# Two last stages of a graph network run as one merged stage, with a 512-column aggregation and routed weights fetched per tile

## The chip, the cores and the metric

One core of a Trainium2 chip runs the kernel. The metric is the device time of one execution in microseconds (us).

## What is computed

The input `x` holds 8 graphs of 1024 nodes with 128 features, and `adj` a 1024 x 1024 float32 adjacency matrix for each graph. Four layers are added to `x` one after the other, each behind a layer norm: a graph layer with an MLP, a top-2-of-8 expert layer, a second graph layer, and a last layer in which each block of 128 nodes uses one of 16 routed experts. The last two are what matters here.

```
# second graph layer, per graph
xn = layernorm(layernorm(x)) * gamma + beta
s_out, s_in = rsqrt(adj.sum(1)), rsqrt(adj.sum(2))
L = eye - s_out[:, None] * adj * s_in[None, :]
x = x + softplus(xn @ W_self + (L @ xn) @ W_neigh)
# last layer, per tile of 128 nodes; e = route_id[tile]
z = layernorm(x)
h = relu(z @ Wi.T + bi)
for l in (0, 1):
    h = relu(h @ (Ws[l] + Wr[l, e].T) + bs[l] + br[l, e] + h)
x = x + h @ Wo.T + bo
```

## The kernel before

A tile is 128 nodes; there are `T` = 64, `TB` = 8 in a graph. All of `x` stays in on-chip memory. The kernel has four stages: A (first graph layer), B (expert layer, whose rows are scattered to and stored in DRAM), C (second graph layer, with the gather of the expert results in front) and D (last layer). Every engine runs its own program. A stage is a software pipeline written by hand: `lagged` counts steps, and `tile(k)` inside it is the tile that is k steps behind, so what an engine does in one step belongs to several tiles. The order on each engine is the order of the code; semaphores (`wait_ge`, `then_inc`) hold engines to each other. Matrices here are float32 in C and D; one float32 matmul stands in the trace as two passes, each with its own weight load, and a float32 transpose as one.

Stage C, lines 833 to 1083. GpSimd (`stage_c_pool`) issues two indirect gathers (L933) for each tile; a graph's 16 gathers go to one of two buffers `yg`. VectorE adds them to `x` with the router's weights (L971), takes the layer norm (L980 to L999; GpSimd raises to the power -0.5 in L919), and ScalarE scales the result by `s_in` into `xsC` (L1034, eight instructions a graph). That front of graph g is done in the steps before TensorE starts on graph g at lag `MAIN` = 16. TensorE then takes, per tile, eight matmuls of an adjacency block (the stationary operand) with `xsC` (L1065), two transposes (L1072, L1073) and two matmuls with the weights `wsn` (L1082, L1083); ScalarE moves results from PSUM between them (L1024, L1039). The softplus is Abs, Exp, Ln on ScalarE (L1046, L1049, L1052) once a graph, 1024 columns wide, and VectorE adds it to `x` (L1005, L1010). Adjacency blocks come by one DMA of 512 KB a tile on SyncE's queue (L882) as soon as the tile two graphs earlier has been used.

Stage D, lines 1086 to 1208, has lag 7. Per tile VectorE takes statistics and normalizes (L1112, L1124, L1128), TensorE transposes (L1177) and multiplies by `wi` (L1182), by two effective weight matrices (L1194) and by `wo` (L1204, bias L1205), ScalarE moves results and applies Relu (L1155, L1166), and VectorE adds the output to `x` (L1132). The effective weights of a tile are the routed ones, picked from all 16 experts in on-chip memory, plus the shared ones (L1119). All routed weights, 8 MB, are loaded into the two adjacency buffers at the end of C by 16 DMAs (L1100). So D starts its tiles when C's last graph is nearly over: `D_START = T + MAIN + 1`. The output leaves in four DMAs of 1 MB (L1105).

```
D_START = T + MAIN + 1
...
for m in range(TB):
    mm = M.matmul(ps[:, t.s % 2, 0:D], adjT[:, 1 - par, i, m * P:(m + 1) * P], xsC[:, par, m],
                  start=(m == 0), stop=(m == TB - 1))
```

Of the kernel before, what the change touches and what calls it, by code (L numbers as in the profile page):

```python
# [61 lines left out]
UD = 16  # L62
# [47 lines left out]
def build(nc, inp, out):  # L110
    with ExitStack() as ctx:
# [26 lines left out]
        ew_f = sb("ew_f", [P, E, HE])  # L138
# [3 lines left out]
        ew1 = sb("ew1", [P, E * 2, HE], F16)  # L142
        ew2 = sb("ew2", [P, E, 2 * HB * D], F16)
        eb1 = sb("eb1", [P, E * HB])
        eb2 = sb("eb2", [P, E, D])
# [29 lines left out]
        def carver(start=0):  # L175
            at = [start]

            def carve(shape, dt=F32):
                n = 1
                for k in shape:  # L180
                    n *= k
                words = (n * mybir.dt.size(dt) + 3) // 4
                a = work[:, at[0]:at[0] + words]
                at[0] += words
                assert at[0] <= WORK, at[0]
# [26 lines left out]
        s_aggf = sem("s_aggf")  # L212
# [27 lines left out]
        c_q = sem("c_q")  # L240
# [10 lines left out]
        c_abs = sem("c_abs")  # L251
# [23 lines left out]
        r_zero = sem("r_zero")  # L275
# [35 lines left out]
        b_gelu = sem("b_gelu")  # L311
# [48 lines left out]
        tables = sb("tables", [P, 1640])  # L360
        at_t = [0]

        def wt(shape, dt=F32):
            n = 1
            for k in shape:
                n *= k
            a = tables[:, at_t[0]:at_t[0] + n]
            at_t[0] += n
            assert at_t[0] <= 1640, at_t[0]
            if dt != F32:  # L370
                a = a.bitcast(dt)
            names = " ".join("abcd"[:len(shape)])
            return a.rearrange(f"p ({names}) -> p {names}", **dict(zip("abcd", shape)))
# [11 lines left out]
        at_over = at_t[0]  # L385
        hit2 = wt([TPS[0], 2, E])
        at_t[0] = at_over
        over = wt([NTS[0], E])
        part = wt([NTS[0], E])
# [9 lines left out]
            (gcol[:, 0:2], "gcol"), (ew_f[:].rearrange("p e h -> p (e h)"), "ew1"), (eb1[:], "eb1"),  # L399
# [10 lines left out]
            (ew_f[:].rearrange("p e h -> p (e h)"), "ew2"), (eb2[:].rearrange("p e d -> p (e d)"), "eb2"),  # L410
# [222 lines left out]
        def expert_weights_dve(dve):  # L633
# [82 lines left out]
        def stage_b_sp(sp):  # L716
            for j in range(NT + STORE_LAG):
                if j < NT:
# [15 lines left out]
                    if j % ADJ_EVERY == 0 and 0 <= i < TB:  # L734
# [3 lines left out]
                        sp.dma_start(adjT[:, 1, i], in_ap["adjT"][0, :, i]).then_inc(c_adj[1], 16)  # L738
# [100 lines left out]
        xnC = wc([2, TB, D])  # L839
        xsC = wc([2, TB, D])  # L840
        soft = wc([TB, D])
        qC = wc([2, D])
        YG_AT = 5 * TB * D + 2 * D
        wc = carver(YG_AT)
        yg = wc([2, TB, 2, D])
        gexp = wc([T])
        qxT = wc([2, 2 * D])
        bnC = wc([TB, 6])
        mvC = wc([TB, 2])
        rsC = wc([TB])  # L850
        places = wc([2, TB, 2], U32)
        gden = wc([T])
        HALF = TB // 2
        FRONT, MAIN = TB, 2 * TB
        LAG_C = MAIN + 15

        D_START = T + MAIN + 1
        D_BEGUN = T + LAG_C - D_START

        def begin_d(eng, emit_d):  # L860
            return lambda step: emit_d(eng, at_step(step - D_START, T)) if step >= D_START else None

# [11 lines left out]
        def stage_c_sp_loop(sp):  # L874

            b_is_over(sp, 1)
            for i in range(TB):
                sp.dma_start(adjT[:, 0, i], in_ap["adjT"][1, :, i]).then_inc(c_adj[0], 16)
            for g in range(2, B):
                for i in range(TB):  # L880
                    sp.wait_ge(c_agg, (g - 2) * TB + i + 1)
                    sp.dma_start(adjT[:, 1 - g % 2, i], in_ap["adjT"][g, :, i]).then_inc(c_adj[1 - g % 2], 16)  # L882
# [24 lines left out]
        def stage_c_pool(pool):  # L907
# [27 lines left out]
            lagged(emit, T, LAG_C, following=begin_d(pool, emit_d_pool))  # L935
# [23 lines left out]
        def emit_c_dve(tile):  # L959
                V, dve = nc.vector, nc.vector  # L960
                if t := tile(FRONT):
                    par, i = t.s // TB, t.s % TB
                    tiles = [t.n - i + k for k in range(TB)]
                    if i in (0, 2):
                        h = i // 2
                        dve.wait_ge(c_gath[par][h], graph_loads(t) * (2 * HALF * 16))
# [581 lines left out]
```

## Time and profile before

| what | value |
|---|---|
| median of 3 runs (lowest, highest) | 946.77 us (943.19, 947.68) |
| profiled execution: time, span | 944.93 us, 943.1 us |
| TensorE matmul busy | 852.9 us, 90% |
| VectorE busy | 641.2 us, 68% |
| ScalarE busy | 574.7 us, 61% |
| GpSimd busy | 487.6 us, 52% |
| mean granted TensorE clock | 0.963 |
| stage C on TensorE | about 544 to 732 us |
| stage D on TensorE | about 733 to 938.5 us |

Time is the execution's device time; the span is from the first to the last recorded instruction or transfer and is 1.8 us shorter here. Busy is the time in which an engine had at least one instruction running. The granted clock is a share of TensorE's full 2.4 GHz. An engine that is idle may still be what sets the pace of another, which is why the waits and the timeline are read beside the busy times.

### The profile page before, as it was taken

To read this page: it belongs to the slowest core of one execution; us is meant where nothing else is said; L and a number is where in the kernel's file an instruction comes from. 1 tells how busy PE (TensorE), PEld (TensorE's weight loads), DVE (VectorE), ACT (ScalarE), POOL (GpSimd) and SP (SyncE) were. 2 spreads that over 40 slices of the span, in tenths; PEclk is the share of its full clock that TensorE was granted. 3 is DMA by queue.
4 is the path that set the end of the run, shared out by engine and by line. 5 is a ranking of instruction groups with operands and counts; after the bars stand their busy time and mean duration, and the time that the engine had idled before them with its cause. 6 is when DMAs were issued, how large, how long until landed. Compare 5 with 4: busy or idle time off the path is not lost.

```text
span 943.1 us, 24522 instructions
## 1 busy us (share of the span) xinstructions
PE 852.9 (90%) x7496; PEld 732.4 (78%) x7496; DVE 641.2 (68%) x2225; ACT 574.7 (61%) x1304; POOL 487.6 (52%) x710
## 2 busy tenths in 40 slices
PE   1999998999999987899599788888889899999997
PEld 1777876778778765677477588888889799999997
DVE  7557888777887776787377945555562766666663
ACT  1746775766777655566367515555556766666664
POOL 3324787887887565692006677777740422222220
PEclk9979999999999997999799998999989899999999
DMA  8640614235051235778778589867866001010001
GB/s 355 268 180 1 269 46 183 98 136 207 26 219 32 79 113 167 206 236 247 227 211 235 154 306 297 245 206 221 242 182 204 25 2 46 2 46 2 30 19 46
DMA packets 90027, 141.86 MB, mean 150 GB/s; under 512 B 9896, under 2 KB 72872, under 8 KB 87851
## 3 DMA queue, kind: packets, MB, share of 16 engines
q1 hardware_dynamic: 81706, 123.50, 38.9%
q0 software_dynamic: 8192, 16.79, 6.2%
q8 instruction: 63, 1.03, 0.5%
q14 instruction: 66, 0.53, 0.2%
HBM read 104.87 MB, written 29.36 MB: 142 GB/s over the span
## 4 chain that ended last, share of the span: by engine, by line
PE 67%; POOL 11%; DVE 10%; issue 7%; ACT 2%; DMA 2%; SPq 1%; DVEq 0%; ACTq 0%; POOLq 0%
PE ps L1194 12%; PE ps L1457 11%; POOL work L933 9%; PE ps L1479 5%; PE ps L776 5%; PE ps L792 5%; PE ps L1467 4%; PE ps L1473 3%; PE ps L1182 3%; PE ps L1204 3%; PE ps L1065 3%; PE ps L764 2%; PE ps L1468 2%; PE ps L1177 2%; POOL work L919 1%
## 5 line engine op out<-in xcount | busy, mean ns | idle before, releaser
L533 POOL DMA_INDIRECT expert_rows<-work x128 | 134.9, 1054 | 46.7 <-issue 29.6
L933 POOL DMA_INDIRECT work<-expert_out,work x128 | 132.9, 1038 | 43.7 <-issue 37.0
L1457 PE MATMUL ps<-work,adjT 128*128 128x129 f32 x1024 | 131.6, 282 | 20.0 <-DVE work L1328 20.0
L1457 PEld LDWEIGHTS ps<-work,adjT 128*128 128x128 f32 x1024 | 122.6, 195 | 19.9 <-issue 19.9
L1119 DVE TENSOR_TENSOR work<-adjT,ws 128x512 f32<-128x512 f32 x128 | 88.4, 692 | 61.5 <-PE ps L1194 60.9
L1065 PE MATMUL ps<-work,adjT 128*128 128x128 f32 x1024 | 129.9, 282 | 0.0
L1194 PE MATMUL ps<-work 128*128 128x128 f32 x1024 | 126.7, 277 | 0.0
L1065 PEld LDWEIGHTS ps<-work,adjT 128*128 128x128 f32 x1024 | 124.9, 199 | 0.0
L1194 PEld LDWEIGHTS ps<-work 128*128 128x128 f32 x1024 | 121.2, 194 | 0.1
L1166 ACT ACTIVATE work<-ps,btab 128x128 f32<-128x128 f32 x256 | 80.1, 363 | 44.7 <-PE ps L1194 42.0
L1143 POOL TENSOR_SCALAR work<-work 128x1 f32<-128x1 f32 x64 | 15.2, 238 | 159.1 <-DVE work L1124 116.2
L804 ACT ACTIVATE adjT<-ps,eb 128x512 f32<-128x512 f32 x92 | 58.2, 683 | 56.9 <-PE ps L776 56.5
L792 PEld LDWEIGHTS ps<-work,adjT 128*128 128x128 f16 x1104 | 67.5, 100 | 15.6 <-issue 5.6
L971 DVE SCALAR_TENSOR_TENSOR x<-work,gw,x 128x128 f32<-128x128 f32 x128 | 36.6, 348 | 58.3 <-DMA work<-expert_out,work 57.8
L776 PE MATMUL ps<-adjT,ew 128*128 128x512 f16 x276 | 70.5, 394 | 5.7 <-issue 5.3
L1412 ACT ACTIVATE work<-adjT 128x1024 bf16<-128x1024 f32 x64 | 66.8, 1043 | 14.2 <-DMA adjT<-in_adjT 14.2
L792 PE MATMUL ps<-work,adjT 128*128 128x128 f16 x1104 | 71.3, 223 | 4.2 <-issue 4.2
L1339 DVE SCALAR_TENSOR_TENSOR work<-work,epsx,ps 128x128 f32<-128x128 f32 (+1 forms) x128 | 38.7, 344 | 50.8 <-PE ps L1457 50.8
L1479 PE MATMUL ps<-w,work 128*128 128x128 f32 x512 | 70.0, 281 | 1.1 <-DVE x L1332 1.1
L1024 ACT ACTIVATE work<-ps,s_out_neg 128x128 f32<-128x128 f32 x64 | 23.2, 363 | 77.6 <-PE ps L1065 77.6
L1407 ACT ACTIVATE work<-work 128x512 f32<-128x512 f32 x64 | 40.4, 631 | 44.9 <-DVE work L1323 44.9
L1479 PEld LDWEIGHTS ps<-w,work 128*128 128x128 f32 x512 | 64.5, 198 | 1.3 <-issue 1.3
(191 smaller groups left out, 1814.5 us busy)
## 6 DMA issues: line engine op xcount, KB each, us to landing
adjT<-in_adjT SPq DMA_DIRECT2D x8, 4096.0 KB, 14.1
adjT<-in_adjT SPq DMA_DIRECT2D x64, 512.0 KB
adjT<-expert_rows SPq DMA_DIRECT2D x46, 256.0 KB
expert_out<-work SPq DMA_DIRECT2D x46, 256.0 KB, 3.5
adjT<-in_wr SPq DMA_DIRECT2D x16, 512.0 KB, 3.6
work<-ew SPq DMA_DIRECT2D x46, 128.0 KB
expert_rows<-work SPq DMA_DIRECT2D x18, 256.0 KB, 2.3
out<-x SPq DMA_DIRECT2D x4, 1024.0 KB, 3.9
```

The source lines that it names most:

```text
L533: G.indirect_dma_start(xs_rows, bass.IndirectOffsetOnAxis(slot[:, ring, k, i:i + 1], 0), zhl[:, ring, i, :], None).then_inc(r_scat[phase(t ...
L776: mm = M.matmul(ps[:, 1 + 2 * (t.n % 2) + c, 0:TS], ew1[:, bass.ds(e * 2 + w, 1), c * P:(c + 1) * P].rearrange("p a b -> p (a b)"), zTb[:, ...
L792: mm = M.matmul(ps[:, 5 + t.n % 2, s * D:(s + 1) * D], hhl[:, t.n % 3, a, c * TS + s * P:c * TS + (s + 1) * P], w2t[:, t.n % W2R, k * D:(k ...
L804: ge = S.activation(hT[:, t.n % 2, c], ps[:, 1 + 2 * (t.n % 2) + c, 0:TS], ACT.Gelu, bias=eb1[:, bass.ds(e * HB + c, 1)], scale=1.0 / WSCALE)
L933: G.indirect_dma_start(yg[:, par, i, k, :], None, y_rows[q], bass.IndirectOffsetOnAxis(places[:, par, i, k:k + 1], 0)).then_inc(c_gath[par ...
L1065: mm = M.matmul(ps[:, t.s % 2, 0:D], adjT[:, 1 - par, i, m * P:(m + 1) * P], xsC[:, par, m], start=(m == 0), stop=(m == TB - 1))
L1119: V.tensor_tensor(weff[l][:, t.s % 2], wrv[l][:, bass.ds(e, 1)].rearrange("p a c h -> p (a c) h"), ws[:, l * HB:(l + 1) * HB], ALU.add).th ...
L1166: ins = S.activation(hD[l][:, t.s % 2, c * P:(c + 1) * P], src, ACT.Relu, bias=bias)
L1194: mm = M.matmul(ps[:, 2 + 2 * l + t.s % 2, c * P:(c + 1) * P], weff[l][:, t.s % 2, k, c * P:(c + 1) * P], hD[l][:, t.s % 2, k * P:(k + 1) ...
L1412: S.activation(junk_n.rearrange("p (a b) -> p a b", b=P), adjT[:, p, :, i * P:(i + 1) * P], ACT.Identity, accum_out=dout[:, t.n:t.n + 1]). ...
L1457: mm = M.matmul(ps[:, t.s % 2, 0:D + 1], adjT[:, p, i, m * P:(m + 1) * P], xn[:, p * TB + m, :], start=(m == 0), stop=(m == TB - 1))
L1479: M.matmul(ps[:, 6, 0:D], sT[:, t.s % 2, c * P:(c + 1) * P], w2[:, c, :], start=(c == 0), stop=False)
```

## The change

C and D become one loop, `merged`, in which every engine does D's part and C's part of a step in turn. `D_START` is now `LAG_C + 1` = 29: D's first tile enters 29 steps behind C's first, when the first half graph's softplus has been added. TensorE does D's part first.

The aggregation is turned round: `xsC` is the stationary operand and the adjacency is the moving one, 512 columns (half a graph) at a time, two such matmuls in each step. The result comes out transposed in one PSUM bank (`C_AGG`), and VectorE multiplies it by `s_out`, which has been spread over the partitions by DMA through DRAM (`s_rows`, `sB`), into `aggTs`. The per-tile transposes of the aggregate fall away with ScalarE's copies L1024 and L1039; `xnC` is transposed four tiles at once in two steps of each graph, and ScalarE copies each four (`xnT`). Softplus and its addition now run on half graphs of 512 columns, so Exp and Ln each come twice a graph. Two matmuls with `wsn` per tile remain, at lag `MAIN + 5`.

The routed weights of one tile, both layers, 512 KB, come by a DMA of their own into a ring `wr` of `WRR` = 4; the address is read from `route` by SyncE. Before it issues the DMA of tile n, SyncE waits until TensorE has done layer 1 of tile n-4. VectorE adds the shared weights in place. PSUM banks of D are single now (`D_H`, `D_O`), and bank 7 is shared by D's transposes and C's (`D_TR`, `C_TR`). The output leaves in eight DMAs of 512 KB. Space for the ring comes from the expert weights of stage B (`espace`). Some semaphores that stood beside others are dropped.

```diff
-        D_START = T + MAIN + 1
+        C_AGG, C_TR, C_O0, C_O1 = 0, 7, 2, 3
+        D_TR, D_O, D_H = 7, 1, (4, 5, 6)
+        LAG_C = MAIN + 12
+        D_START = LAG_C + 1
+        LAST = D_START + T + LAG_D
...
+            for step in range(MAIN, LAST + 1):
+                tile, d = at_step(step, T), d_tile(step)
+                if (t := tile(MAIN + 5)) and t.g + 2 < B:
+                    i = t.n % TB
+                    if i % HALF == 0:
+                        sp.wait_ge(c_agg, halves_of(t.g) + i // HALF + 1)
+                    sp.dma_start(adjT[:, slot_of(t.g), i], in_ap["adjT"][t.g + 2, :, i]).then_inc(c_adj[slot_of(t.g)][i // HALF], 16)
...
+                if t := d(1):
+                    at_least(sp, d_h[L1], t.n - (WRR - 1))
+                    e = sp.value_load(route[0:1, t.n:t.n + 1], min_val=0, max_val=E1 - 1)
+                    sp.dma_start(wr[:, t.n % WRR], in_ap["wr"][:, :, bass.ds(e, 1)].rearrange("p l a h -> p l (a h)")).then_inc(d_wr[t.n % WRR], 16)
...
+                V.tensor_tensor(aggTs[:, h], ps[:, C_AGG], sB[:, t.g % 2, h * HALF * D:(h + 1) * HALF * D], ALU.mult).then_inc(c_scale, 1)
...
+        def emit_cd_act(step):
+            emit_front_act(at_step(step, T))
+            emit_d_act(d_tile(step))
+            emit_soft_act(at_step(step, T))
...
-                    for m in range(TB):
-                        mm = M.matmul(ps[:, t.s % 2, 0:D], adjT[:, 1 - par, i, m * P:(m + 1) * P], xsC[:, par, m],
-                                      start=(m == 0), stop=(m == TB - 1))
+                for m in (2 * j, 2 * j + 1):
+                    mm = M.matmul(agg, xsC[:, par, m], adjT[:, slot_of(t.g), h * HALF:(h + 1) * HALF, m * P:(m + 1) * P],
+                                  start=(m == 0), stop=(m == TB - 1))
...
+            if (t := tile(FRONT)) and t.n % TB >= 6:
+                h = t.n % TB - 6
+                pe.wait_ge(c_xn, t.g + 1)
...
+                at_least(pe, c_tc, halves_of(t.g) + h)
+                at_least(pe, d_zt, d_transposes_until(t.n + FRONT))
+                for k in range(HALF):
+                    mm = M.transpose(ps[:, C_TR, k * P:(k + 1) * P], xnC[:, h * HALF + k], ident[:])
+                mm.then_inc(c_tr, 1)
...
+        def emit_cd_pe(step):
+            emit_d_pe(d_tile(step))
+            emit_c_pe(at_step(step, T))
...
+                    at_least(pe, d_r[l + 1], t.n)
...
+                if l == 0 and (t := tile(2)):
+                    pe.wait_ge(d_z, t.n + 1)
+                    at_least(pe, d_zt, t.n)
+                    at_least(pe, c_tc, c_transposes_before(t.n + 2 + D_START))
+                    M.transpose(ps[:, D_TR, 0:P], zD[:, t.s % 2], ident[:]).then_inc(d_tr, 1)
```

On TensorE, one tile of C and one step of D stood like this before, C's in the middle of stage C and D's in the middle of stage D, far apart in the program (names ahead of the arrow are written, behind it read; `xN` counts equal instructions).

```order
L1065 MATMUL ps<-work,adjT 128x128 [waits c_adj1,c_q,c_xs]
L1065 MATMUL ps<-work,adjT 128x128 x7
L1072 MATMUL ps<-ident,work 128x128 [waits c_tc,c_q]
L1073 MATMUL ps<-ident,work 128x128
L1082 MATMUL ps<-wsn,work 128x128 [waits c_tc]
L1083 MATMUL ps<-wsn,work 128x128
```

```order
L1177 MATMUL ps<-ident,work 128x128 [waits d_zt,d_z]
L1182 MATMUL ps<-work,wi 128x128 [waits d_r0,d_zt]
L1182 MATMUL ps<-work,wi 128x128
L1194 MATMUL ps<-work 128x128 [waits d_r1,d_r0,d_weff0]
L1194 MATMUL ps<-work 128x128 x3
L1194 MATMUL ps<-work 128x128 [waits d_r2,d_r1,d_weff1]
L1194 MATMUL ps<-work 128x128 x3
L1204 MATMUL ps<-wo,work 128x128 [waits d_x,d_r2]
L1204 MATMUL ps<-wo,work 128x128
L1205 MATMUL ps<-rows,ones 128x128
```

In the changed kernel a step in the middle of the merged stage holds both. The rows begin inside D's layer 0 (L1258) of the second of the two steps of a graph that also transpose `xnC` (L1182). Lines are those of the changed kernel; L1265 is D's transpose, L1271 and L1272 its output, L1156 the aggregation, L1172 and L1173 the matmuls with `wsn`.

```order
L1258 MATMUL ps<-tables,espace 128x128 x3
L1265 MATMUL ps<-ident,espace 128x128 [waits c_tc,d_zt,d_z]
L1258 MATMUL ps<-tables,espace 128x128 [waits d_r2,d_r1,d_weff1]
L1258 MATMUL ps<-tables,espace 128x128 x3
L1271 MATMUL ps<-wo,tables 128x128 [waits d_x,d_r2]
L1271 MATMUL ps<-wo,tables 128x128
L1272 MATMUL ps<-rows,ones 128x128
L1156 MATMUL ps<-adjT,work 128x512 x2
L1172 MATMUL ps<-wsn,work 128x128
L1173 MATMUL ps<-wsn,work 128x128
L1182 MATMUL ps<-ident,work 128x128 [waits d_zt,c_tc,c_xn]
L1182 MATMUL ps<-ident,work 128x128 x3
```

D's transpose has moved behind layer 0 (L1258), waits for `c_tc` too, and eight 128-column matmuls with the adjacency have become two of 512 columns.

On SyncE's queue the adjacency loads, the routed weights and the output stood one behind the other.

```order
L878 DMA adjT<-in_adjT 128x1024 [waits b_store12,b_store11,b_store10]
L878 DMA adjT<-in_adjT 128x1024 x7
L882 DMA adjT<-in_adjT 128x1024 [waits c_agg] x48
L1100 DMA adjT<-in_wr 128x1024 [waits c_agg] x16
L1105 DMA out<-x 128x2048 [waits d_x] x4
```

Now they alternate, and each fetch of routed weights (L932) waits for `d_h2`, here in the middle of the merged stage, with the output of one graph (L935) between them.

```order
L932 DMA espace<-in_wr 128x2x512
L925 DMA adjT<-in_adjT 128x1024
L931 TENSOR_LOAD route [waits d_h2]
L931 ISA x2
L932 ISA
L932 DMA espace<-in_wr 128x2x512
L935 DMA out<-x 128x1024 [waits d_x]
L931 TENSOR_LOAD route [waits d_h2]
L931 ISA x2
L932 ISA
L932 DMA espace<-in_wr 128x2x512
```

The 16 loads of all experts are gone; 64 fetches of one tile's weights stand between the 48 adjacency loads.

## Rows read from the trace of the kernel before

**Rows 1.** The two stages by window: us, busy us per engine (instructions), granted clock, DMA share, GB/s

```profile
544.00:732.00 188.00, 166.47 (x1411) 164.63 (x1410) 98.63 (x355) 94.56 (x219) 117.55 (x125) 0.94 0.77 238
760.00:920.00 160.00, 160.00 (x1347) 150.47 (x1347) 108.77 (x312) 109.79 (x362) 41.06 (x104) 1.00 0.06 22
```

**Rows 2.** Waits of the second graph stage: who <- for whom: us in total, times, longest

```profile
DVE x L971 <- DMA work<-expert_out,work: 57.8, 13, 8.8
PE ps L1082 <- ACT work L1039: 21.5, 7, 6.1
```

**Rows 3.** Timeline of GpSimd, third graph's gathers: start us, us, engine, line, operation

```profile
552.62 0.21 POOL L929 COPY work<-back 128x16 uint32<-128x16 uint32 x1
...
575.73 0.94 POOL L933 DMA_INDIRECT work<-expert_out,work  x1 [0.30 <-issue]
...
585.29 1.67 POOL L919 TENSOR_TENSOR work<-work,mhalf 128x8 f32<-128x8 f32 x1
```

**Rows 4.** Timelines of VectorE, ScalarE and TensorE, third graph

```profile
580.38 2.31 DVE L971 SCALAR_TENSOR_TENSOR x<-work,gw,x 128x128 f32<-128x128 f32 x8 [5.28 <-DMA work<-expert_out,work]
...
587.07 2.24 DVE L999 SCALAR_TENSOR_TENSOR work<-work,lng 128x128 f32<-128x128 f32 x8 [0.61 <-POOL work L919]
...
589.35 2.44 ACT L1034 ACTIVATE work<-work,s_in 128x128 f32<-128x128 f32 x8 [0.57 <-DVE work L999]
...
592.10 0.49 PE L1082 MATMUL ps<-wsn,work 128*128 128x128 f32 x2 [1.49 <-ACT work L1039]
```

**Rows 5.** Timeline of one tile of the second graph stage

```profile
551.01 1.95 PE L1065 MATMUL ps<-work,adjT 128*128 128x128 f32 x16
...
552.80 0.27 PE L1072 MATMUL ps<-ident,work 128*128 128x128 f32 x1
...
553.00 0.37 ACT L1024 ACTIVATE work<-ps,s_out_neg 128x128 f32<-128x128 f32 x1 [1.82 <-PE ps L1065]
...
553.02 0.39 PE L1082 MATMUL ps<-wsn,work 128*128 128x128 f32 x2
...
553.47 1.95 PE L1065 MATMUL ps<-work,adjT 128*128 128x128 f32 x16
```

**Rows 6.** Timeline of the last stage: the same transpose of two tiles in turn

```profile
800.02 0.33 PE L1177 MATMUL ps<-ident,work 128*128 128x128 f32 x1
...
803.11 0.33 PE L1177 MATMUL ps<-ident,work 128*128 128x128 f32 x1
```

**Rows 7.** Timeline of a bfloat16 matmul and its reader; one line of one-column matmuls

```profile
251.35 0.38 PE L1468 MATMUL ps<-rows,ones 3*128 3x512 bf16 x1
...
251.77 0.60 ACT L1417 ACTIVATE work<-ps 128x512 f32<-128x512 f32 x1 [0.79 <-PE ps L1468]
...
L1436 PE MATMUL ps<-gcol,ew_f x32: 249/251/354, 57.7 to 61.7; 128*128 128x1 f32 x32
```

**Rows 8.** Groups of instructions, 560 to 945 us: busy us, mean ns, idle before

```profile
L1119 DVE TENSOR_TENSOR work<-adjT,ws 128x512 f32<-128x512 f32 x128 | 88.4, 692 | 61.5 <-PE ps L1194 60.9 <-issue 0.5
L1166 ACT ACTIVATE work<-ps,btab 128x128 f32<-128x128 f32 x256 | 80.1, 363 | 44.7 <-PE ps L1194 42.0 <-PE ps L1205 2.4
...
L1049 ACT ACT_TABLE_LOAD x8 | 10.3, 1283 | 0.1
```

**Rows 9.** DMA view of 544 to 732 us: queues, then an issue's us to landing

```profile
q1 hardware_dynamic: 11035, 37.70, 62.4%
q0 software_dynamic: 3328, 6.82, 14.0%
...
adjT<-in_wr SPq DMA_DIRECT2D x16, 512.0 KB, 3.6
```

**Rows 10.** Timeline of the end

```profile
938.31 0.22 PE L1205 MATMUL ps<-rows,ones 3*128 3x128 bf16 x1
938.57 0.29 DVE L1132 TENSOR_TENSOR x<-x,ps 128x128 f32<-128x128 f32 x1 [0.79 <-PE ps L1205]
938.88 0.33 SPq L1105 DMA_DIRECT2D out<-x  x1
```

More of the change, by code:

```diff
@@ L173, in build, with carver @@
         work = sb("work", [P, WORK])
-        def carver(start=0):
+        EWORDS = 7168
+        espace = sb("espace", [P, EWORDS])
+        def carver(start=0, space=work, size=WORK):
             at = [start]
@@ L872, in begin_c, with d_tile @@
             return following
[L874 to L882, printed above, removed]
+        def d_tile(step):
+            return at_step(step - D_START, T)
         def b_is_over(eng, q):
@@ L934, in emit @@
                                              bass.IndirectOffsetOnAxis(places[:, par, i, k:k + 1], 0)).then_inc(c_gath[par][i // HALF], 16)
-            lagged(emit, T, LAG_C, following=begin_d(pool, emit_d_pool))
+            for step in range(LAST):
+                emit_d_pool(pool, d_tile(step))
+                emit(at_step(step, T))
         def prepare_c_dve():
@@ new lines, in emit_c_dve @@
+            if (t := tile(MAIN + 11)) and t.n % HALF == 0:
+                half = t.n // HALF
+                h = half % 2
+                dve.wait_ge(c_ln, half + 1)
+                V.scalar_tensor_tensor(soft[:, h], ps[:, C_O0 + h], 0.0, soft[:, h], ALU.max, ALU.add).then_inc(c_sp, 1)
+            if (t := tile(MAIN + 12)) and t.n % HALF == 0:
+                half = t.n // HALF
+                dve.wait_ge(c_sp, half + 1)
+                xg = x[:, t.n:t.n + HALF, :].rearrange("p t d -> p (t d)")
+                V.tensor_tensor(xg, xg, soft[:, half % 2], ALU.add).then_inc(c_x, 1)
@@ L1012, in prepare_c_act, with emit_begun_dve, emit_cd_dve @@
+        def emit_begun_dve(tile):
+            emit_c_dve(tile)
+            emit_front_dve(tile)
+        def emit_cd_dve(step):
+            emit_c_dve(at_step(step, T))
+            emit_d_dve(d_tile(step))
+            emit_front_dve(at_step(step, T))
         def prepare_c_act():
@@ new lines, in emit_soft_act @@
+        def emit_soft_act(tile):
+            S, act = nc.scalar, nc.scalar
+            if (t := tile(MAIN + 9)) and t.n % HALF == 0:
+                half = t.n // HALF
+                h = half % 2
+                act.wait_ge(c_pre, t.n + HALF)
+                at_least(act, c_x, half - 1)
+                S.activation(soft[:, h], ps[:, C_O0 + h], ACT.Abs).then_inc(c_exp, 1)
+                act.wait_ge(c_exp, 2 * half + 1)
+                S.activation(soft[:, h], soft[:, h], ACT.Exp, scale=-1.0).then_inc(c_exp, 1)
+            if (t := tile(MAIN + 10)) and t.n % HALF == 0:
+                half = t.n // HALF
+                act.wait_ge(c_exp, 2 * half + 2)
+                S.activation(soft[:, half % 2], soft[:, half % 2], ACT.Ln, bias=1.0).then_inc(c_ln, 1)
@@ L1205, in emit_d_pe, with merged @@
                 M.matmul(o, ones[0:3, :], rows[:, H0 + D:H0 + 2 * D], start=False, stop=True).then_inc(d_o, 1)
-        def stage_d_pe(pe):
-            lagged(lambda tile: emit_d_pe(pe, tile), T, LAG_D, begun=D_BEGUN)
+        def merged(emit_cd):
+            for step in range(C_BEGUN, LAST):
+                emit_cd(step)
         @block.sync
```

451 lines of the change are left out of this document (217 added, 234 removed).

## The prediction

> **What bounds the kernel now.** I first read the two last stages by window, since a share over the whole span mixes them [rows 1]. In the last stage, D, TensorE is busy in all 160.00 of 160 us: it is the bound, and each tile costs it 3.09 us [rows 6]. In the second graph stage, C, it is busy 166.47 of 188 us, and it need not be: its tile takes 2.46 us when nothing holds it [rows 5], so 64 tiles are 157 us of work. The view of waits names who is late: VectorE waited 57.8 us for gathered expert rows, and TensorE 21.5 us behind ScalarE's L1039 [rows 2]. GpSimd's timeline shows why. The places for graph 2 (counting from 0) are copied at 552.62, the last of its gathers is issued at 575.73 [rows 3], and the rows land before 580.38. So gathers pass at one graph in about 23 us while TensorE needs 8 x 2.46 = 19.7. VectorE, GpSimd and ScalarE then work in turn, and `xsC` of graph 2 is ready at 589.35 + 2.44 = 591.8 [rows 4]; TensorE goes on at 592.1. ScalarE is in program order, so its copy L1039 stood behind L1034: the wait named L1039 is a wait for the front.
>
> **The remaining work before.** From 592.1 to the span's end at 943.1 are 351 us. Of these 48 x 2.46 + 64 x 3.09 = 316 are TensorE's work, and 35 are gather waits, the passage from C to D, and the drain. That is the largest gain possible without less work. The merge hides gathers by giving TensorE 8 x 5.36 us of work a graph.
>
> **The aggregation.** Before, a tile has 16 float32 passes of 128 columns (551.01 to 552.80, 0.112 each), two transposes to 553.02 (0.11 each) and four passes with `wsn` to 553.47 (0.45) [rows 5]. Now two wide matmuls are four passes of 512 columns. No float32 pass as wide stands in the trace, so I bound it. Above: four narrow ones, 0.448, with nothing gained. Below: one column a cycle at 2.4 GHz, 0.213. A wait tells them apart. ScalarE starts 0.42 after the start of a bfloat16 matmul of 512 columns [rows 7], of which 0.213 is the columns, leaving 0.21. The last narrow float32 pass starts at 551.01 + 15 x 0.112 = 552.69 and ScalarE at 553.00 [rows 5]: 0.31 less 0.21 is 0.10 for 128 columns, two cycles a column. I take 0.427, or 1.71 a tile. Transposes fall from two to one a tile.
>
> A pass with one column took (61.7 - 57.7)/31 = 0.129 us [rows 7], so a narrow pass may be held by its weight load as well. The Trainium skill (TensorE: Matmul & The Clock Gate, LDWEIGHTS) gives a load of 128 columns 107 ns, and its section on weight-path modes gives float32 no fast load; the 0.129 agrees in kind. This matters only for the rival below.
>
> **A step in the merged stage** on TensorE is 3.09 (D) + 1.71 + 0.45 + 0.11 = 5.36 us, 42.9 a graph. Does anything else take longer? At 3.09 a tile, the 160 us of D are 51.8 tiles, so VectorE's D part is 108.77/51.8 = 2.1 and ScalarE's 2.12; C costs them 98.63/8 = 12.3 and 94.56/8 = 11.8 a graph [rows 1]. VectorE comes to 29 us a graph. ScalarE loses L1024 and L1039, gains two copies of 512 columns (0.60 each, the nearest is L1417 [rows 7]) and two table loads of 1.28 [rows 8]: about 28. GpSimd has 24 for gathers and 8 x 41.06/51.8 = 6.3 for D: 30. All are under 42.9. The merge then costs nothing on average; only crowded steps can cost.
>
> **The crowded step.** ScalarE does the front first, then D, then softplus. In steps whose number is 5 modulo 8 it has finished D at about 3.7 us after TensorE's start (Relu of layer 2 waits for the matmuls that end at 2.4), then Abs 0.6, table load 1.28, Exp 0.6: 6.2. In step 6 come eight scalings, 2.44 [rows 4], D 2.12, table load and Ln 1.9; in step 7 the copy of four transposes, 0.6: it ends at 13.3. TensorE starts step 7 at 5.25 + 5.68 = 10.9 (a step with four transposes is 0.44 longer) and reaches D's transpose, which waits for that copy, 1.35 later at 12.3. I charge 1.1, with the semaphore 1.2 us, for graphs 3 to 7: 6 us. Bounds: none if ScalarE runs ahead, 15 if it is late in both halves. Behind that transpose stand layer 1, the output and C's part, and VectorE waits for the output.
>
> **The fill.** Graphs 0 and 1 stay bound by the front: D's first tile enters only at step 29. Up to `xsC` of graph 2 things stand as before, except that VectorE now has three instructions of 512 columns between its gather sums and L999. At L1119's 0.69 [rows 8], with D's first statistics, that is 2.5, less 0.61 it waited anyway [rows 4]: 1.9 late. Step 31 also ends with a copy and four transposes that wait for it, 0.6 + 0.4. TensorE starts step 32 at 591.8 + 1.9 + 1.0 = 594.7.
>
> **The sum.** From there: aggregation 48 x 1.71 = 82.1, `wsn` for 53 tiles (five are behind) 23.9, 40 transposes 4.4, D 64 x 3.09 = 197.8: 308.2. With 6 for the crowded steps and 1 for a lower clock after the wait, TensorE ends at 909.9. Before, VectorE's last add starts 0.26 after the last matmul and the output of 1 MB leaves from 938.88 to 943.1, 4.2 us [rows 10]. Half of it is spared: the DMA queue moved 37.70 MB in 62.4% of 188 us [rows 9], 321 GB/s, so 1.6. The span ends at 909.9 + 0.6 + 2.6 = 913.1, 30.0 earlier. The profiled run took 944.93, so 914.9; the median stood 1.8 above it: **917 us**.
>
> **Transfers.** Routed weights go from 8 to 33.5 MB. A graph moves 4.19 of these, 4.19 of adjacency, 0.52 of factors and 1.05 gathered. At 321 GB/s, and 6.82/(0.140 x 188 us) = 259 GB/s for the gathers [rows 9], that is 31.8 of 42.9 us, a share of 0.74, like C's 0.77 [rows 1]. The cover for the cost of nothing is the ring. The fetch for tile n+4 may start 2.4 into a step, and layer 0 wants it 0.45 into the third step after: 3 x 5.36 - 1.9 = 14.2 us, less about 2 for the issue and VectorE's adds, leaves 12.2 for landing; when D runs alone 5.4. One such DMA took 3.6 [rows 9].
>
> **Rivals.** (1) The hand-overs are tighter than I see: D's PSUM banks are single, and each engine interleaves two stages. For it: in every step each engine now waits for the others in two stages. Against: in D, ScalarE is busy 69% and TensorE never idle [rows 1]. At 0.2 to 0.4 us in 48 steps it costs 10 to 19: 927 to 936. (2) The slower one: the fetch comes late. Queued behind adjacency and gathers it lands in more than 12.2 us, and the step becomes (landing + 3.9)/3. It eats the 30 us when each of 48 steps grows by 0.62, a landing of 14.0; at 16 the step is 6.63 and the time 978. For it: the share of 0.74, and that SyncE's queue is in order; against: 3.6 us measured, though in the same stage. (3) The narrow pass is held by its weight load and the wide one runs a column a cycle: 48 x 0.85 = 41 us less, 876. For it, the one-column pass; against, the 0.10 us. The same page of the Trainium skill (Back-to-back issue gap) says that load and matmul together set the spacing, 81 ns at 128 columns and 131 at 512, which speaks for this rival; the 0.112 a pass here is neither.
>
> **How the numbers follow.** The forecast, 905 to 925: 0.64. Rival 1, up to 940: 0.19. Rival 2: 0.10. Rival 3: 0.04. Smaller gains of other causes: 0.03. The range 900 to 938 leaves out most of rivals 2 and 3 and the end of 1. A difference under 0.5%, 4.7 us, could not be told from none here: faster means below 942.0, slower above 951.5. Rival 2 gives slower 0.08; 0.05 is for within.
>
> **What would show it.** In the changed profile: TensorE busy in all but some 7 us after the third graph starts at about 595; a wide pass at 0.43; steps of 5.3 to 5.7, D's transpose waiting about 1.2 once a graph for ScalarE's copy of 512 columns; VectorE with no long wait for gathers there. Wrong: waits of VectorE for `wr` transfers, a wide pass at 0.21, or many waits of TensorE under 0.5 us.

## The result and the profile after

The changed kernel took **935.53 us** (median of 4 runs, 934.03 to 937.47) against 946.38 us for the kernel before on the same chip (4 runs): a ratio of 0.9898, interval 0.9868 to 0.9928, so some 10 us faster. The forecast was 917 us, 30 us less than before. The time lies near the upper end of the range of 900 to 938. The direction held, and so did the mechanism inside the merged stretch; two thirds of the gain did not come.

The changed profile by window, the long merged stretch and a stretch of the last layer alone; the columns are those of [rows 1]:

```profile
615.00:860.00 245.00, 242.01 (x1559) 190.38 (x1558) 162.16 (x536) 156.67 (x423) 130.67 (x171) 1.00 0.63 208
904.00:920.00 16.00, 16.00 (x134) 14.98 (x132) 10.29 (x29) 9.81 (x34) 3.83 (x10) 1.00 0.57 160
```

TensorE is busy in 242 of 245 us; in C it was 166 of 188 [rows 1]. Nothing else is near its limit. VectorE's longest waits there name no transfer; a fetch of routed weights lands in 4.2 us (adjacency 5.9), and the adds that use them waited 4.9 us in the whole run. The rival of the late fetch is out. The page's groups and issues:

```profile
L1204 DVE TENSOR_TENSOR espace<-espace,ws 128x512 f32<-128x512 f32 x128 | 82.0, 681 | 4.9 <-DMA espace<-in_wr 4.9
...
adjT<-in_adjT SPq DMA_DIRECT2D x64, 512.0 KB, 5.9
espace<-in_wr SPq DMA_DIRECT2D x64, 512.0 KB, 4.2
```

One whole step of TensorE's timeline (start, us, engine, line), from one use of `wi` to the next, answers to [rows 5, 6]:

```profile
719.97 0.61 PE L1248 MATMUL ps<-espace,wi 128*128 128x128 f32 x4
720.41 1.06 PE L1258 MATMUL ps<-tables,espace 128*128 128x128 f32 x8
721.31 0.27 PE L1265 MATMUL ps<-ident,espace 128*128 128x128 f32 x1
721.41 1.06 PE L1258 MATMUL ps<-tables,espace 128*128 128x128 f32 x8
722.31 0.61 PE L1271 MATMUL ps<-wo,tables 128*128 128x128 f32 x4
722.85 0.22 PE L1272 MATMUL ps<-rows,ones 3*128 3x128 bf16 x1
723.00 1.99 PE L1156 MATMUL ps<-adjT,work 128*128 128x512 f32 x4
724.83 0.38 PE L1172 MATMUL ps<-wsn,work 128*128 128x128 f32 x2
725.05 0.39 PE L1173 MATMUL ps<-wsn,work 128*128 128x128 f32 x2
725.27 0.61 PE L1248 MATMUL ps<-espace,wi 128*128 128x128 f32 x4
```

A step without transposes is 5.30 us where 5.25 was worked out (3.09 + 1.71 + 0.45). Read start to start: the four wide passes take 1.83 here with the tail of the 3-row matmul ahead of them, and 0.43 each when one follows another. The crowded step exists as well. TensorE's waits from 615 to 860 us, and then from 862 us on, when the aggregation ends:

```profile
PE ps L1265 <- ACT work L1103: 3.0, 5, 0.8
```

```profile
PE ps L1271 <- DVE x L1193: 3.0, 3, 1.2
PE ps L1248 <- ACT tables L1239: 1.2, 1, 1.2
PE ps L1258 <- ACT tables L1239: 1.1, 3, 0.5
```

In the merged stretch D's transpose (L1265) waits for the copy L1103 in one step of a graph: that step is 6.39 to 6.82 us long, where its like without the wait takes 5.74.

Where the time went is told by three marks: TensorE's first wide pass, its first use of `wi` (step 32), the end of the span.

| profiled execution | first pass of C | to step 32 | to the end | span |
|---|---|---|---|---|
| forecast | 544.1 | 50.6 | 318.4 | 913.1 |
| changed kernel | 552.1 | 57.5 | 326.1 | 935.7 |
| changed kernel again (x5) | 549.5 | 56.6 | 326.8 | 933.0 |

So three parts missed, by 5 to 8, by 6 to 7 and by 8 us. The middle one is in this timeline of the changed kernel:

```profile
583.67 1.07 POOL L983 DMA_INDIRECT work<-expert_out,work  x1 [0.30 <-issue]
...
590.39 2.32 DVE L1048 SCALAR_TENSOR_TENSOR x<-work,gw,x 128x128 f32<-128x128 f32 x8 [4.38 <-DMA work<-expert_out,work]
594.53 0.66 DVE L1024 TENSOR_TENSOR work<-ps,espace 128x512 f32<-128x512 f32 x1
595.10 2.22 POOL L969 TENSOR_TENSOR work<-work,mhalf 128x8 f32<-128x8 f32 x1
595.34 3.19 PE L1156 MATMUL ps<-adjT,work 128*128 128x512 f32 x4 [4.10 <-DVE work L1024]
598.34 2.19 DVE L1077 SCALAR_TENSOR_TENSOR work<-work,lng 128x128 f32<-128x128 f32 x8
599.42 0.60 ACT L1121 ACTIVATE work<-ps 128x512 f32<-128x512 f32 x1 [10.15 <-PE ps L1173]
601.33 0.63 ACT L1123 ACTIVATE work<-work 128x512 f32<-128x512 f32 x1
601.87 2.43 ACT L1111 ACTIVATE work<-work,s_in 128x128 f32<-128x128 f32 x8
604.32 1.28 ACT L1127 ACT_TABLE_LOAD   x1
605.61 0.63 ACT L1127 ACTIVATE work<-work 128x512 f32<-128x512 f32 x1
606.15 0.57 ACT L1103 COPY work<-ps 128x512 f32<-128x512 f32 x1
606.86 0.30 PE L1265 MATMUL ps<-ident,espace 128*128 128x128 f32 x1 [2.68 <-ACT work L1103]
606.99 1.88 PE L1156 MATMUL ps<-adjT,work 128*128 128x512 f32 x4
```

Read it backwards. TensorE must do step 31 before step 32, and D's transpose in it waits for the copy L1103. That copy stands on ScalarE behind the eight scalings L1111 and the logarithm L1127. The scalings stand behind the exponential, which waited for TensorE's L1173; and that waited for VectorE's scaling L1024, which stands behind the gather sums L1048, and these wait for transfers: the last gather of graph 2 is issued at 583.67 and its sum starts at 590.39.

### The profile page after: what moved, and what is told of

Read it like the earlier page. It is cut to its first block, busy times and chain, and to the rows that moved or that the text cites. A ratio compares the mean times of both kernels' runs of the same rounds, so it can differ in the third digit from the quotient of the medians.

```text
span 935.7 us, 22518 instructions
## 1 busy us (share of the span) xinstructions
PE 839.3 (90%) x6665; PEld 654.7 (70%) x6665; DVE 644.4 (69%) x2258; ACT 561.0 (60%) x1232; POOL 509.3 (54%) x710
## 4 chain that ended last, share of the span: by engine, by line
PE 72%; DVE 10%; issue 6%; ACT 4%; POOL 3%; DMA 3%; SPq 1%; ACTq 1%; DVEq 0%; POOLq 0%
PE ps L1520 11%; PE ps L1258 11%; PE ps L1156 9%; PE ps L1542 6%; PE ps L779 5%; PE ps L795 5%; PE ps L1530 4%; PE ps L1536 4%; PE ps L1271 3%; PE ps L1248 3%; POOL work L983 2%; PE ps L767 2%; PE ps L1531 2%; DMA work<-expert_out,work 1%; PE ps L1172 1%
## 5 line engine op out<-in xcount | busy, mean ns | idle before, releaser
L1156 PE MATMUL ps<-adjT,work 128*128 128x512 f32 x256 | 128.3, 627 | 15.6 <-DVE work L1024 15.6
L1520 PEld LDWEIGHTS ps<-work,adjT 128*128 128x128 f32 x1024 | 124.7, 198 | 21.2 <-issue 21.2
L1258 PE MATMUL ps<-tables,espace 128*128 128x128 f32 x1024 | 132.7, 276 | 1.1 <-ACT tables L1239 1.1
L1258 PEld LDWEIGHTS ps<-tables,espace 128*128 128x128 f32 x1024 | 124.3, 192 | 1.6 <-issue 1.5
L1239 ACT ACTIVATE tables<-ps,btab 128x128 f32<-128x128 f32 x256 | 79.5, 366 | 19.6 <-PE ps L1272 10.0
L1204 DVE TENSOR_TENSOR espace<-espace,ws 128x512 f32<-128x512 f32 x128 | 82.0, 681 | 4.9 <-DMA espace<-in_wr 4.9
L1156 PEld LDWEIGHTS ps<-adjT,work 128*128 128x128 f32 x256 | 45.1, 195 | 54.0 <-issue 51.0
L779 PE MATMUL ps<-adjT,espace 128*128 128x512 f16 x276 | 70.6, 393 | 5.4 <-issue 4.8
L1406 DVE SCALAR_TENSOR_TENSOR work<-work,epsx,ps 128x128 f32<-128x128 f32 (+1 forms) x128 | 38.6, 343 | 50.7 <-PE ps L1520 50.6
L1230 ACT COPY espace<-ps 128x128 f32<-128x128 f32 x64 | 16.8, 263 | 85.7 <-PE ps L1265 85.6
L1530 PE MATMUL ps<-w,work 128*128 128x512 f16 x192 | 52.4, 382 | 10.6 <-DVE work L1390 9.1
```

The lines of the kernel that those rows point to most:

```text
L779: mm = M.matmul(ps[:, 1 + 2 * (t.n % 2) + c, 0:TS], ew1[:, bass.ds(e * 2 + w, 1), c * P:(c + 1) * P].rearrange("p a b -> p (a b)"), zTb[:, ...
L1156: mm = M.matmul(agg, xsC[:, par, m], adjT[:, slot_of(t.g), h * HALF:(h + 1) * HALF, m * P:(m + 1) * P], start=(m == 0), stop=(m == TB - 1))
L1204: V.tensor_tensor(w, w, ws[:, l * HB:(l + 1) * HB], ALU.add).then_inc(d_weff[l], 1)
L1239: ins = S.activation(hD[l][:, t.s % 2, c * P:(c + 1) * P], ps[:, D_H[l], c * P:(c + 1) * P], ACT.Relu, bias=bias)
L1258: mm = M.matmul(ps[:, D_H[l + 1], c * P:(c + 1) * P], wr[:, t.n % WRR, l, k * HE + c * P:k * HE + (c + 1) * P], hD[l][:, t.s % 2, k * P:(k ...
L1520: mm = M.matmul(ps[:, t.s % 2, 0:D + 1], adjT[:, p, i, m * P:(m + 1) * P], xn[:, p * TB + m, :], start=(m == 0), stop=(m == TB - 1))
```

## Experiments

**Is it the first layer, or that run?** x5 is the changed kernel unaltered; x3 and x12 put back the semaphore `s_aggf`, which the change had dropped; x4 drops it in the kernel before.

```
+ ins.then_inc(s_aggf, 1)          # after the plain copy of a tile's aggregate
- dve.wait_ge(s_aggv, t.n + 1)
+ dve.wait_ge(s_aggf, t.n + 1)
```

> The changed kernel once more, unaltered. Theory: 5 of the 6.4 us by which its first graph layer ended late in the first trace were that execution's own (the granted clock stood at 0.94 there between 150 and 200 us, against 1.00 in the kernel before), so this run's layer ends at 343.5 to 345 us and the time is 931 to 935 us. Rival: the dropped semaphore costs all of it; the layer ends at 347 to 349 us again and the time is 935 to 937 us.

> The changed kernel with the semaphore s_aggf back in stage A, so that VectorE's subtraction waits for the second sum and not for the copy of din. Theory (one of the dropped semaphores makes VectorE's busiest step of each four 0.2 us longer, 14 times, and that is most of the 6.4 us by which stage A ends late): stage A 3 to 6 us shorter, time 930 to 933. Rival (stage A differs from run to run): no difference beyond 1 us.

> The base of these three once more, on their chip, so that they can be compared with it: 930.5 to 933 us. Its first graph layer should end at 342 to 345 us, as in the other kernels that have the copies' own semaphore, where those without it ended at 343.5 to 348.7.

> The kernel before with s_aggf dropped alone: the subtraction waits for the copy of din. Theory of the semaphore: 3 to 6 us slower than before, 949 to 952. Rival (stage A differs from run to run): same as before within 1 us.

x5: 934.45 us, ratio 0.9870 (0.9834 to 0.9906): the time is the theory's, the first layer's end at 347.4 the rival's. x3: 931.84 (0.9845, 0.9816 to 0.9875), as the theory had it; x12: 934.48 (0.9873, 0.9852 to 0.9894), above the 930.5 to 933 expected; x4: 948.43 (1.0027, 1.0005 to 1.0048), between its two accounts. Later pairs are x2 and x6 below (0.9876, 0.9834), x14 and x9 (0.9840, 0.9794). In all four comparisons (the changed kernel and x5 together against x3 and x12 together; x4 against the kernel before; x2 against x6; x14 against x9) the kernel with the semaphore is ahead, by 0.0025 to 0.0046 of the time: **2.4 to 4.4 us**. Of single runs, x5 and x12 don't differ; x4's interval against its base just excludes no effect. The traces point the same way. The last pass of the first layer starts at 342.3 to 345.1 us in the eight traces with it and at 343.5 to 348.7 in the eight without it, 2.7 us apart in the mean. Two of them:

```profile
L1520 PE MATMUL ps<-work,adjT x1024: 272/275/554, 21.2 to 348.7; 128*128 128x129 f32 x171
```

```profile
L1522 PE MATMUL ps<-work,adjT x1024: 272/275/554, 20.0 to 343.1; 128*128 128x129 f32 x171
```

The first is the changed kernel, the second x12. In each of the 64 steps VectorE's L1409 now starts 0.18 to 0.19 us after L1407, where the same pair stands 0.12 apart in x12, since it waits for the copy just issued. That is 4.4 us in all, the most it can cost if every step runs at VectorE's pace. Of the rest of the 6.4 us by which the first trace ends this layer late, 1.2 are a later first pass; what the remainder is, no run shows.

**What do the other parts of the change do without the merge?** In x1 D starts when C is over, all else as changed. x7 is x1 with VectorE's scaling of each graph's first half earlier.

```
- D_START = LAG_C + 1
+ D_START = T + MAIN + 1
```

```
- if (t := tile(MAIN + 4)) and t.n % HALF == 0:          # x7 only, the scaling L1024
+ if (t := tile(MAIN + 2)) and t.n % TB == 0 or (t := tile(MAIN + 4)) and t.n % TB == HALF:
```

> The changed kernel with D_START back at T + MAIN + 1: C and D one after the other, all else of the change kept. Theory (the merge pays by hiding gathers, some 20 us, since in the changed kernel TensorE is busy in nearly all of its time from 610 us on): C is paced by gathers again at about 23.5 us a graph, its last graph ends near 745 (before 732, and the start of C stands 8 later), D follows with 64 x 3.1 us, 945 to 955. Rival (the merge itself is worth nothing, the other parts gave the 11 us): 932 to 940.

> The kernel with the two stages apart (977.4 us), with VectorE's scaling of every graph's first half two steps earlier, ahead of the second pair of gather sums. Theory: the order of VectorE's work, not any engine's load, made 26 us of the second layer's graph; with it mended a graph takes 24 to 25 us, which is what GpSimd's sixteen gathers at 1.25 us and its 3 to 4 us of other work need: 962 to 969 us. Rival: the period is that of the gathers' transfers or of TensorE's wide passes, and the time stays at 973 to 978 us.

x1: **977.44 us** (1.0324, 1.0287 to 1.0361), later than either account. The marks divide the 33.1 us by which its span of 976.2 exceeds that of before: 1.5 ahead of C, 20.5 in C (545.7 to 758.2, against 544.2 to 736.2), 11.1 in D (218.0 against 206.9). In D, VectorE's adds waited 42.1 us, 55 times, from 770 to 960 us, for weights that now come tile by tile at the last layer's own pace. TensorE waited for such an add itself only once, 0.60 us, and most of its steps take 3.14 us (before 3.10). Beside that small difference, every eighth step, seven in all, takes 3.75 to 3.89 and one more 4.01, and the first five are slower than before by some 3 us in all. A graph's output is issued on SyncE's queue 2.3 us before each of those seven steps begins, ahead of the next fetch; that this makes them long is not tested. In C it is the waits of x1 that tell:

```profile
ACT work L1121 <- PE ps L1173: 88.7, 15, 13.0
...
DVE work L1029 <- ACT work L1127: 50.5, 8, 6.7
PE ps L1156 <- DVE work L1024: 43.5, 13, 11.4
```

The ring is the one of the timeline above, now once in each graph. x7 took 970.41 us (1.0253, 1.0206 to 1.0300): 7 less where 8 to 15 were expected, and between its two accounts. C is 200.7 us, 25.1 a graph and 11.8 us less than in x1 (in this execution it began 5.5 us later); the order of VectorE's work was part of it. So the merge is worth 42 us against x1, and it hides a C and a D that the rest of the change had made 31 us slower. The merge doesn't cover the first two graphs; what the slower C costs there is not measured by itself.

**What sets the start of the merged stage?** x2 does VectorE's scaling of the first halves of graphs 0 and 1 two steps earlier. x6 is x2 with `s_aggf`. x8 issues one gather a tile: it leaves out the second expert's row and adds the first one's in its place.

```
- if (t := tile(MAIN + 4)) and t.n % HALF == 0:
+ if (t := tile(MAIN + 2)) and t.n in (0, TB) or (t := tile(MAIN + 4)) and t.n % HALF == 0 and t.n not in (0, TB):
```

```
- for k in range(2):            # gathers of a tile
+ for k in range(1):
```

> VectorE's scaling of halves 0 and 2 (L1024) is emitted two steps earlier, ahead of the gather sums L1048 that wait for transfers. Theory (the fill is late because the scaling stands behind a gather wait): the waits of TensorE of 11.5 us at 559 and of 4.1 at 591 go, the third graph starts 3 to 5 us earlier, time 930 to 933 against 935.5. Rival (the front of graph 2 is late by its own chain, and TensorE's waits only hide it): same within 1 us, the wait appears elsewhere before the third graph.

> The changed kernel with both earlier edits together: the separate semaphore of the plain copies is back, and VectorE scales the first halves of graphs 0 and 1 two steps earlier. Theory: the two act in different stages and add, 3.0 and 1.4 to 3.7 us under the changed kernel: 928 to 931 us. Rival: they share the gain, since graph 2's gathers set the start of the merged stage however early the work ahead of it ends: 931 to 933 us.

> The changed kernel with eight gathers a graph in place of sixteen: the row of the second expert is not fetched, and the sums use the first expert's row twice. GpSimd then needs some 13 us a graph in place of 24. Theory: the start of the merged stage is late because graph 2's rows are gathered late; it starts at 595 to 601 us in place of 609.6, and the time is 920 to 928 us. Rival: the start is set by the order of the hand-overs among TensorE, VectorE and ScalarE, and the time is 932 to 937 us.

x2: 932.53 us (0.9876, 0.9839 to 0.9913). x6: 930.82 (0.9834, 0.9793 to 0.9875). x8: **917.58** (0.9690, 0.9647 to 0.9733), lower than expected: its step 32 starts at 591.7, where 595 to 601 was the forecast. The first two times looked like the theory, but their marks refuse it: from the first pass of C to step 32 they take 57.7 and 58.2 us, no less than the 57.5 and 56.6 without the edit. The wait only changed its name:

```profile
PE ps L1182 <- DVE work L1077: 13.6, 3, 8.8
PE ps L1265 <- ACT work L1103: 4.6, 3, 3.9
```

That is x2, and in the changed kernel the first stood at 1.2 us. With half the gathers (x8) the stretch from the first pass of C to step 32 is 42.2 us, and the rest (326.6) is unchanged. Gathers set the start of the merged stage, as the forecast had it; but behind the last norm there is a tail that gathers don't explain. From the start of L969 to step 32 are 14.5 us in the changed kernel, 14.6 in x2 and 14.9 in x8.

**Is it ScalarE's order?** x9 leaves `s_aggf` in and does four of a graph's eight scalings in step 6 and four in step 7, behind the copy. x14 is the same without `s_aggf`; x13 is x9 with x2's edit.

```
- if (t := tile(FRONT)) and t.n % TB == 6:
+ if (t := tile(FRONT)) and t.n % TB >= 6:
+     h = t.n % TB - 6
...
-     for k in range(TB):
+     for k in range(h * HALF, (h + 1) * HALF):
          ins = S.activation(xsC[:, par, k], xnC[:, k], ACT.Copy, scale=s_in[:, n0 + k:n0 + k + 1])
```

> The changed kernel with the copies' own semaphore back (931.8 us), and ScalarE's eight scalings of a graph in two lots: four in step 6 and four in step 7, behind the copy of the transposes. Theory: that copy, on which TensorE waits once a graph (6.0 us in all, 2.7 of them in the fill), stands 1.2 us earlier: 928 to 930.5 us. Rival: the copy waits for the logarithm ahead of it and not for the scalings, or the late scalings hold the aggregation: 931 to 934 us.

> The changed kernel with only the scalings in two lots, the copies' own semaphore left out as the change had it. Theory: the semaphore is worth 1 to 3 us in the first graph layer, which ends at 343.5 to 349 us here: 927.5 to 930 us. Rival: it is worth nothing that can be told: 925.5 to 927.5 us.

> The kernel with the scalings in two lots and the copies' own semaphore (926.5 us), with VectorE's scaling of the first halves of graphs 0 and 1 two steps earlier once more. Theory: earlier scaling alone paid nothing in the fill (57.7 and 58.2 us from the second graph layer's first pass to step 32, against 56.7 to 57.9 without), since TensorE then ran dry behind the late copy and came back at half clock; with the copy 1.2 us earlier that is smaller, and the fill falls from 55.8 to 54 or 55 us: 924.5 to 926 us. Rival: the fill is set by the gathers alone, 55.5 to 56.5 us, and the time stays at 926 to 928 us.

x9: **926.45 us** (0.9794, 0.9772 to 0.9816), 8.0 under its base x12 on the same chip and better than the theory's 928. x14: 929.77 (0.9840, 0.9806 to 0.9874), in the theory's range. x13: 925.61 (0.9796, 0.9761 to 0.9832), no better than x9: the time lies in the theory's range, but by luck, as its stretch to step 32 is 57.5 and not the 54 or 55 expected. The semaphore and the split are therefore worth having, the earlier scaling is not. ScalarE and TensorE of x9 at the same place:

```profile
596.06 1.26 ACT L1113 ACTIVATE work<-work,s_in 128x128 f32<-128x128 f32 x4
...
598.62 0.63 ACT L1130 ACTIVATE work<-work 128x512 f32<-128x512 f32 x1
...
599.24 0.58 ACT L1104 COPY work<-ps 128x512 f32<-128x512 f32 x1
599.72 1.28 ACT L1113 ACTIVATE work<-work,s_in 128x128 f32<-128x128 f32 x4
599.97 0.30 PE L1268 MATMUL ps<-ident,espace 128*128 128x128 f32 x1 [0.77 <-ACT work L1104]
```

TensorE waits 0.77 in place of 2.68, and in the merged stretch not at all:

```profile
615.00:860.00 245.00, 245.00 (x1588) 193.50 (x1588) 163.16 (x532) 155.46 (x426) 126.71 (x167) 1.00 0.64 208
```

**Or the shared bank?** In x10 the transpose of D no longer shares a PSUM bank with C's transposes; it goes beside D's output, in bank 1. By the Trainium skill (PSUM — Partial Sum Buffer, PSUM bank collisions raise a hardware error) two engines must not touch the same partitions of one bank at the same time. No run here shows such a collision. The transpose is therefore ordered against the output's users instead. x11 is x10 with x9's split. Both have `s_aggf`.

```
- D_TR, D_O, D_H = 7, 1, (4, 5, 6)
+ D_TR, D_O, D_H = 1, 1, (4, 5, 6)         # columns 256 to 383
- at_least(pe, c_tc, c_transposes_before(t.n + 2 + D_START))   # ahead of D's transpose
+ at_least(pe, d_x, t.n - 4)
- at_least(pe, d_zt, d_transposes_until(t.n + FRONT))          # ahead of C's transposes
+ pe.wait_ge(d_zt, min(t.n + 5, T))        # ahead of D's output
```

> The same base (931.8 us), with the transpose of the last layer's tile in the PSUM bank of that layer's output in place of the bank that it shared with the second graph layer's transposes; it waits for VectorE's last add in place of ScalarE's copy of 512 columns. Theory: the shared bank made the 6.0 us of waits, of which most go: 925 to 928.5 us. Rival: the waits move, since the second graph layer's own transposes and VectorE's add are late in the same steps: 930 to 934 us.

> Both of these edits together. Theory: with the bank apart the copy holds only the second graph layer's next transposes, and the split takes another 0.5 to 1 us: 924 to 928 us. Rival: no different from the bank alone, within 1 us.

x10: **943.06 us** (0.9962, 0.9946 to 0.9979), 8.6 slower than its base; x11: 935.62 (0.9882, 0.9862 to 0.9902). Both are worse than either account. The wait moved. TensorE's waits of x10 from 612 to 862 us, and one of them in its timeline:

```profile
PE ps L1272 <- ACT espace L1230: 6.9, 5, 1.7
PE ps L1265 <- DVE x L1193: 1.8, 3, 1.0
```

```profile
681.16 2.43 ACT L1112 ACTIVATE work<-work,s_in 128x128 f32<-128x128 f32 x8
...
683.49 0.24 ACT L1230 COPY espace<-ps 128x128 f32<-128x128 f32 x1
...
683.88 0.68 PE L1272 MATMUL ps<-wo,tables 128*128 128x128 f32 x4 [1.66 <-ACT espace L1230]
...
684.65 2.89 PE L1157 MATMUL ps<-adjT,work 128*128 128x512 f32 x4
```

The output now waits in step 6 for a copy that is queued behind the eight scalings. Splitting the scalings takes most of that wait away: in x11, over the same stretch, it is

```profile
PE ps L1274 <- ACT espace L1232: 1.0, 2, 0.5
```

But the scalings are not all of it. x11 is still 9.2 us slower than x9, which has the same split and the shared bank: steps 32 to 79 take 261.9 us in place of 254.8, and the rest 71.0 in place of 67.8. So the new order costs time by itself. TensorE's waits from 612 to 862 us explain 2.9 of those 7.1 us; the rest is open.

The marks of the other kernels, with their spans:

| kernel | first pass of C | to step 32 | to the end | span |
|---|---|---|---|---|
| x12, `s_aggf` | 546.7 | 57.4 | 326.4 | 930.6 |
| x3, `s_aggf` | 548.5 | 58.0 | 325.6 | 932.0 |
| x2, early scaling | 546.9 | 57.7 | 325.6 | 930.2 |
| x6, early scaling, `s_aggf` | 545.4 | 58.2 | 326.3 | 929.9 |
| x8, half the gathers | 549.5 | 42.2 | 326.6 | 918.3 |
| x9, split | 546.9 | 55.8 | 322.6 | 925.3 |
| x13, split, early scaling | 543.7 | 57.5 | 322.1 | 923.3 |
| x14, split, no `s_aggf` | 548.4 | 54.7 | 322.4 | 925.4 |
| x10, own bank | 552.3 | 53.4 | 340.1 | 945.8 |
| x11, own bank, split | 547.8 | 55.2 | 332.9 | 935.9 |

## Why the prediction was wrong, step by step

- **The wide pass** (0.427) is 0.43, or two cycles a column at 2.4 GHz for 512 columns. Rival 3 is out: the wide pass doesn't run a column a cycle. The wide form gains only transposes (1.83 us a tile in the step above, against 16 x 0.112 = 1.79 before).
- **The step** was right to 0.06: 5.305 in place of 5.25 without transposes, 2.6 us in 48 steps.
- **The crowded step** was charged 6 us in graphs 3 to 7 and cost 4.2, by the lengths above. Its mechanism, the copy behind the scalings and the logarithm, was right: x9 took all of it away. Steps 32 to 79 lasted 258.7 us (609.59 to 868.32). My terms give 48 x 5.25 + 10 x 0.44 + 6 + 1 = 263.4, less 4.5 for layers of D that steps 32 to 34 don't have yet: 258.9. That the two agree so well is in part luck: the plain steps are 2.6 longer, the crowded ones and the clock 2.8 shorter.
- **Transfers** never bound the merged stage. Under the cover of C's work the fetch by tile costs nothing. In x1, where it has none, VectorE's adds wait for it and D grew by 11.1 us; how much of that is the fetch's is not shown.
- **The passage to step 32 failed**: "TensorE starts step 32 at 594.7". Counted from the first pass of C it came 6 to 7 us late. In the first trace, with the 7.9 us of its later C added, there are three pieces. First, the last norm (L1077) began at 598.3 in place of 596.9. The prediction let everything up to the gather sums stand "as before". But the sum of the last gather started 6.7 us after that gather was issued (583.67 to 590.39; 7.2 in x5, 6.6 in x12), where it was 4.65 before [rows 3, 4]: 2.1 late, of which VectorE's work behind it gave back 0.6 against what I had allowed. From 584.0 to 590.4 the DMA engines are busy 0.96 of the time, since adjacency loads of SyncE's queue pass there too; that they hold up the gather is likely and not tested. Second, `xsC` was ready 1.3 later still, as ScalarE was in the exponential until 601.96. Third, from `xsC` to step 32 were 5.3 us in place of the 1.0 that I gave "a copy and four transposes". I had worked out ScalarE's queue of steps 5 to 7 in the very paragraph before, for graphs 3 to 7, and did not apply it to graph 2, where the same queue stands with no slack: 1.9 for the logarithm, 0.6 for the copy, and then the whole of TensorE's step 31. That is 1.4 + 1.3 + 4.3 = 7.0.
- **The first layer was left out.** The diff drops `s_aggf`; the prediction names no cost of it. It is worth 2.4 to 4.4 us. I took a semaphore less for a wait less, where VectorE now waits for the instruction that it has just issued.
- **The end was taken as D alone.** All of the last column's 8 us lies behind the start of step 80: 67.3 us where the terms leave 59.4. There the softplus of the last graph meets steps of 3.6 us in place of 5.3, and TensorE waits 5.3 us for ScalarE and VectorE. Sixteen steps at 3.14 and not 3.09 are 0.8. The other 2 I can't assign. This part is read from the trace alone; no run changes the end.

Rival 1, the tighter hand-overs at 927 to 936, came closest in time and not in mechanism: it put 0.2 to 0.4 us into each of 48 steps, and these have 0.06.

What stays open: stages A and B differ by up to 9 us between executions with the same code there (the first pass of C lies at 543.7 in x13 and at 552.3 in x10), which is most of the difference between single traces, and part of x9's 8.0 us: its marks show 5.3. The semaphore's size rests on four comparisons, none of which is far outside what chance gives. And the last 8 us, those of the end, have no experiment.

## What to carry to other kernels

When two stages are merged, write out every engine's queue for the first merged round as for the steady one; there each in-order queue is met with nothing ahead of it, and the price was larger here than in any later round. Move the long job whose reader comes later (eight scalings) behind the short one that the bound engine waits for (a copy): that alone gave 4 to 8 us in the medians (x14 and x9), 5.3 by the marks. And judge an edit by the marks of its own stage: the earlier scaling looked like a gain in the total of x2 and x6 and had none where it acts.

## What the runs showed of the hardware that was not expected

A short wait of TensorE can cost more than its length, as the granted clock is at times low behind it. Four windows of the changed kernel, in the columns of [rows 1]: the work after the wait of 11.53 us, steady work, the work after the wait of 4.10 us, and the work after the wait of 2.68 us that ends at 606.86, where the clock stays full:

```profile
570.70:577.00 6.30, 6.30 (x13) 2.95 (x14) 4.13 (x16) 2.10 (x8) 5.19 (x5) 0.62 0.69 249
577.00:591.00 14.00, 14.00 (x58) 8.06 (x56) 4.79 (x20) 5.95 (x9) 10.17 (x13) 1.00 0.65 216
...
595.40:599.00 3.60, 3.60 (x8) 1.80 (x9) 3.46 (x14) 0.00 (x0) 3.25 (x2) 0.57 0.98 323
...
607.00:612.00 5.00, 4.68 (x21) 2.86 (x21) 3.29 (x11) 1.65 (x5) 4.22 (x6) 1.00 0.47 121
```

In x10 even a wait of 1.66 us is followed by a window at 0.66:

```profile
684.00:689.00 5.00, 5.00 (x17) 3.29 (x18) 1.75 (x5) 3.19 (x7) 0.00 (x0) 0.66 0.72 229
```

Its clock is 0.90 from 684 to 686 us and 0.50 from 686 to 689. That step took 9.31 us (679.71 to 689.02), 3.6 more than the 5.74 of one without a wait, of which 1.66 are the wait. Its like in the other four graphs, with waits of 1.2 to 1.5 us and a clock of 1.00 behind them, took 7.2 to 7.5.

So the length of the wait does not decide it alone. Waits of 2.7 us in x12 and 3.1 in x5 were followed by full clock too, one of 2.05 in x3 by 0.57 over the next 4 us, and one of 3.07 in x8 by 0.60. After waits of 0.4 to 0.8 us no low window is seen. The levels are full speed and, in part of these windows, half of it. The Trainium skill (TensorE: Matmul & The Clock Gate, Part 1) has the throttled state as the default that activity lifts, and the low windows, which all stand behind idle time, agree.

It is also part of why the earlier scaling paid nothing. In x6 the wait for L1104 is 4.25 us, the granted clock behind it 0.50, and the aggregation of that step took 3.4 us (598.46 to 601.88) in place of 1.7. In x2 the wait is 3.87 us and the clock 0.50 as well; that takes more than the 0.7 us by which its last norm came sooner after the first pass of C.
